# The first graph sum writes its fp32 cell counts to HBM, and the three later count sums read them back

## The chip, the cores and the metric

The kernel runs on one core of a Trainium2 chip. The metric is the device time of one execution in microseconds (us), lower is better. The engines are TensorE (PE in the rows; PEld is its weight load), VectorE (DVE), ScalarE (ACT), GpSimd (POOL) and SyncE (SP), beside 16 DMA engines that all queues share.

## The reference

Four pairs of layers update x, 3125 nodes by 256 features. Each pair has a graph layer over 50,000 edges and a feed-forward layer. What matters here are the sums over edges:

```python
# L0 graph layer: agg = segment_sum(x[src], dst); h = (1 + eps) * x + agg; three layers with batch norm, one without
# L1 graph layer: out = segment_sum(edge_vals[:, None] * (features @ kernel)[edge_col], edge_row) + bias
def sage(h, Wl, b, Wr):                                  # L2 graph layer, called twice
    agg = jax.ops.segment_sum(h[src], dst, num_segments=n) * inv_deg[:, None]
    return agg @ Wl.T + b + h @ Wr.T
# L3 graph layer: out = segment_sum(xt[src], tgt); out = out / (deg + 1.0)[:, None]
```

So there are five sums over the same graph: four with plain edge counts (L0, twice in L2, L3) and one with edge weights (L1). The L0 feed-forward layer picks two of 6 experts for each node. The L2 feed-forward layer begins with an attention over another list of 35,893 edges, which must be in the order of their targets.

## The kernel before, in words

**Phases.** The program is a row of phases. Within one each engine runs its own instructions and meets the others by semaphores; all engines meet in a barrier between two phases. So a phase lasts as long as its slowest engine.

**The sums are dense.** The graph is held in HBM as a matrix of 3125 by 3125 cells, cut for 125 partitions (128 rows with spares). A sum is a product of this matrix with the node rows on TensorE. `dense_sum` (L926) does one: `CELL_STEPS` cuts the cells into 32 steps, five for each of six chunks of 500 target nodes (2500 cells a partition each), and two for the last 125 targets. PSUM has room for two chunks, so chunk n may start when the sums of chunk n-2 were taken out.

**Two forms of it.** With two tables (`counts`), the cells are two uint16 tables `edge_counts0` and `edge_counts1`. SP loads a step of both into one of three buffers, VectorE adds them into fp32 (L1054) in one of two buffers, and TensorE multiplies from there. With one table, as in L1 (`edge_weights`, fp32), SP loads straight into one of five fp32 buffers and TensorE waits for the load alone; VectorE then only takes the sums of chunk n out, at step `CHUNK_END[n] + 2`, that is at steps 6, 11, 16, 21, 26 and 31 and after the last. VectorE walks through the 32 steps in program order in either form.

**Work beside a sum.** `beside` is a job that GpSimd runs in the phase. `chain_w` adds the edge weights into `edge_weights` by indirect transfers of one word per partition (L734), 98 windows of four transfers; a window starts when the window before it has landed. Its windows are dealt out to phases: 26 in the first sum, 5, 20, 21 and 5 in the four matrix layers behind it, 2, 2 and 2, and the remaining 15 (60 transfers) in the first experts (`L0f`, six experts). `order` sorts the attention's edges by two digits. For the second digit VectorE counts (L311), places (L344, L349, L354, L362) and casts the slots (L366) beside the first sum of L2 (`NumberingInSum`, the job `aside` of `dense_sum`); after that GpSimd may send the 281 columns (L374): 24 in that phase, 72, 36 and 36 in the three next ones, and the remaining 113 at the start of the second sum of L2. There `Reach` goes on: ScalarE loads the first edge of every lane, VectorE finds the lanes at step 20 (L550), GpSimd fetches 25 times (L533) and VectorE computes the ends at steps 27 to 29.

**NumberingInSum in steps.** Its arguments are the step at which counting begins, the step at which TensorE makes the prefix sums, and how many digits VectorE places between two yields. From the step after the prefix VectorE does one piece per step; what is left over is done in the last step:

```python
        if step == self.at + 1:
            self.order.starts(dve, self.st, self.k, self.ps)
            self.places = self.order.place(self.st, self.k, self.each)
        if self.places is not None:
            next(self.places, None)
        if step == len(CELL_STEPS) - 1:
            for _ in self.places:
                pass
```

With 3 digits a piece there are 27 pieces before the final one, with 4 there are 21.

## Time and profile before

| | us |
|---|---|
| median of 3 runs | 5250.41 |
| lowest and highest | 5244.6, 5260.72 |
| the profiled execution | 5263.19 |
| its span in the profile | 5261.4 |
| TensorE busy in it | 3277.4 |
| GpSimd busy | 2654.7 |
| VectorE busy | 1934.8 |
| ScalarE busy | 615.6 |

The profiled execution is 12.8 us slower than the median, and 1.8 us longer than its own span. No engine is busy for the whole span, because the phases have different limits; which engine ends a phase has to be read phase by phase.

### The profile page before, as it was taken

What the parts mean: (1) busy time and instruction counts of PE and PEld (TensorE: products, weight loads), DVE (VectorE), ACT (ScalarE), POOL (GpSimd) and SP (SyncE); (2) the same over time, 40 slices, a digit from 0 to 9 for tenths busy, and PEclk for the clock granted to TensorE, in tenths of its full rate; (3) what the DMA queues carried; (4) which work ended last, traced back from release to release, by engine and by line L of the source; (5) the groups of instructions that cost most, each with busy time, mean ns of one, the idle gap of its engine ahead of it and who ended that gap; (6) DMA issues with size and microseconds to landing.
All of it is one profiled execution on the core that took longest, in us unless ns stands there. A gap on an engine that the chain in (4) does not pass through costs nothing. (4 is left out here: it accounts for less than half of the span.)

```text
span 5261.4 us, 42582 instructions
## 1 busy us (share of the span) xinstructions
PE 3277.4 (62%) x14652; PEld 2363.1 (45%) x14652; DVE 1934.8 (37%) x3565; ACT 615.6 (12%) x1131; POOL 2654.7 (50%) x2030
## 2 busy tenths in 40 slices
PE   4523002998897195898989689860000967983990
PEld 3423000443345174786644367750000856872880
DVE  8956000323345564204768223431111025330005
ACT  0000000004444032001200000000000320001330
POOL 2877886666676664676100567637765022004005
PEclk9999999999998597999999899975555988986995
DMA  8223544542212285441044004411112653414773
GB/s 310 1 25 98 134 116 101 148 102 17 17 1 31 61 215 145 151 147 40 1 157 145 12 10 165 141 35 19 21 16 69 213 161 131 148 51 124 216 218 87
DMA packets 471090, 525.64 MB, mean 100 GB/s; under 512 B 253945, under 2 KB 395395, under 8 KB 460054
## 3 DMA queue, kind: packets, MB, share of 16 engines
q1 hardware_dynamic: 246374, 370.36, 21.7%
q0 software_dynamic: 183168, 46.88, 10.0%
q10 hardware_dynamic: 41392, 106.37, 5.3%
q8 instruction: 92, 1.51, 0.1%
q14 instruction: 64, 0.52, 0.0%
HBM read 379.43 MB, written 143.57 MB: 99 GB/s over the span
## 5 line engine op out<-in xcount | busy, mean ns | idle before, releaser
L374 POOL DMA_INDIRECT attention_edges_by_digit<-arena x562 | 603.1, 1073 | 631.4 <-DVEq L367 404.8
L734 POOL DMA_INDIRECT edge_weights<-arena x392 | 659.1, 1681 | 371.8 <-DMA edge_weights<-arena 208.3
L734 POOL DMA_INDIRECT edge_counts<-arena x392 | 633.7, 1617 | 225.7 <-issue 136.4
L1054 DVE TENSOR_TENSOR arena<-arena 128x2500 f32<-128x2500 uint16 (+2 forms) x128 | 346.0, 2703 | 575.8 <-PE L0g_sum_sum L989 183.1
L1847 POOL DMA_INDIRECT arena<-results_by_expert,arena x150 | 194.4, 1296 | 671.5 <-issue 427.3
L989 PE MATMUL L0g_sum_sum<-arena 125*128 125x500 f32 (+1 forms) x700 | 267.1, 542 | 418.4 <-DVE arena L1054 418.4
L1412 PE MATMUL L0g_mlp_out<-arena 128*128 128x500 f32 (+1 forms) x1008 | 385.7, 545 | 55.5 <-DVE arena L1366 42.9
L989 PEld LDWEIGHTS L0g_sum_sum<-arena 125*128 125x128 f32 x700 | 125.4, 191 | 555.7 <-DVE arena L1054 418.5
L2217 POOL DMA_INDIRECT arena<-gat_src_rows,arena x282 | 271.2, 962 | 163.9 <-issue 163.9
L1412 PEld LDWEIGHTS L0g_mlp_out<-arena 128*128 128x128 f32 x1008 | 182.2, 192 | 259.0 <-issue 246.2
L993 PE MATMUL L2g_sum_sum<-arena 125*125 125x256 f32 x1250 | 274.9, 384 | 33.2 <-DVE arena L1054 33.2
L993 PE MATMUL L3g_sum_sum<-arena 125*125 125x256 f32 x1250 | 273.0, 382 | 10.0 <-DVE arena L1054 10.0
L993 PE MATMUL L1g_sum_sum<-arena 125*125 125x256 f32 x1250 | 272.2, 381 | 10.4 <-DMA arena<-edge_weights 10.4
L989 PE MATMUL L2g_sum_sum<-arena 125*128 125x500 f32 (+1 forms) x700 | 266.4, 543 | 10.5 <-DVE arena L1054 10.5
L993 PEld LDWEIGHTS L2g_sum_sum<-arena 125*125 125x125 f32 x1250 | 237.7, 190 | 70.4 <-DVE arena L1054 34.0
L993 PEld LDWEIGHTS L3g_sum_sum<-arena 125*125 125x125 f32 x1250 | 236.6, 189 | 46.5 <-DVE arena L1054 10.4
L993 PEld LDWEIGHTS L1g_sum_sum<-arena 125*125 125x125 f32 x1250 | 236.0, 189 | 46.6 <-DMA arena<-edge_weights 10.8
L2255 PE MATMUL L2f_gat_sums_rows<-ident,arena 128*20 128x128 f32 x2 | 0.6, 404 | 403.4 <-DVEq L2317 403.4
L819 DVE TENSOR_TENSOR arena<-equal_t,arena 128x2048 bf16<-128x2048 f32 x98 | 223.9, 2285 | 6.2 <-DVE arena L837 5.2
L1620 POOL DMA_INDIRECT rows_by_expert<-arena x150 | 183.5, 1223 | 75.0 <-issue 54.8
L989 PEld LDWEIGHTS L2g_sum_sum<-arena 125*128 125x128 f32 x700 | 125.8, 191 | 150.5 <-issue 139.7
L1612 POOL IOTA arena<- 1x30 int32 (+2 forms) x3 | 0.4, 149 | 377.4 <-ACTq L141 373.7
(437 smaller groups left out, 5104.6 us busy)
## 6 DMA issues: line engine op xcount, KB each, us to landing
arena<-edge_counts SPq DMA_DIRECT2D x240, 625.0 KB, 5.0
arena<-in_L_ffn_w SPq DMA_DIRECT2D x84, 512.0 KB, 4.2
edge_weights<-arena ACTq DMA_DIRECT2D x25, 1562.5 KB, 5.4
edge_counts<-arena ACTq DMA_DIRECT2D x24, 1562.5 KB, 34.4
arena<-edge_weights SPq DMA_DIRECT2D x30, 1250.0 KB, 5.6
arena<-in_L_ffn_W SPq DMA_DIRECT2D x56, 512.0 KB, 4.1
arena<-rows_by_expert SPq DMA_DIRECT2D x98, 256.0 KB, 3.6
results_by_expert<-arena ACTq DMA_DIRECT2D x98, 256.0 KB, 4.2
```

Of the source, the lines that this page charges most:

```text
L374: pool.indirect_dma_start(table, bass.IndirectOffsetOnAxis(ap=self.slot[k][:, t:t + 1].bitcast(U32), axis=0), self.rec[k][:, t:t + 1], Non ...
L734: pool.indirect_dma_start(self.tables[k], bass.IndirectOffsetOnAxis(ap=self.idx[:, t:t + 1].bitcast(U32), axis=0), self.val[:, t:t + 1], N ...
L819: tt(eq[:, h, 0:WIN * WIN * LANES].rearrange("p (t f) -> p t f", t=WIN), across(ps_t[:, h, :], WIN), over(edges.idx_f[:, w * WIN:w * WIN + ...
L989: last = pe.matmul(ps[:, h, m, 0:cols], rows[:, s, m * LANES:(m + 1) * LANES], now[0:P, at:at + cols], start=start, stop=stop)
L993: last = pe.matmul(ps[0:P, h, j, 0:D], now[0:P, at + j * P:at + (j + 1) * P], rows[:, s, :], start=start, stop=stop)
L1054: dve.tensor_tensor(cells[:, k % n_f, 0:w], raw[:, k % n_raw, 0, 0:w], raw[:, k % n_raw, 1, 0:w], ALU.add).then_inc(converted, 1)
L1412: last = pe.matmul(ps[:, fo, 0:cols], w[:, k, fo * LANES:(fo + 1) * LANES], rhs[:, k, at:at + cols], start=(i == 0), stop=(i == len(parts) ...
L1612: pool.iota(index_i, pattern=[[1, tiles]], base=0, channel_multiplier=0).then_inc(set_, 1)
L1620: pool.indirect_dma_start(table, bass.IndirectOffsetOnAxis(ap=slots[:, i, t:t + 1].bitcast(U32), axis=0), y[:, t, :], None).then_inc(sent. ...
L1847: pool.indirect_dma_start(self.rows[:, t % RING, i, :], None, self.table, bass.IndirectOffsetOnAxis(ap=self.slots[:, i, t:t + 1].bitcast(U ...
L2217: pool.indirect_dma_start(to, None, table, bass.IndirectOffsetOnAxis(ap=at.bitcast(U32), axis=0))\
L2255: done = pe.transpose(ps[0:ROW, i * LANES:(i + 1) * LANES], last[:, i, :], c["ident"])
```

## The change

The first sum (`L0g_sum`) gets an argument `keep`: a third fp32 buffer, and after each conversion SP stores the converted step into a new fp32 table `edge_counts`. VectorE may overwrite a buffer when its store has landed, and SP waits at the end of the phase for all stores. The two sums of L2 and the one of L3 read this table in the form with one table. Six windows (24 transfers) of `chain_w` move from the first sum to the first experts. In L2's first sum the prefix moves from step 7 to step 5, a piece has 4 digits rather than 3, and GpSimd sends 90 columns rather than 24, which leaves 47 of 281 for the second sum.

```diff
 def dense_sum(nc, name, c, a, tables, rows, features=None, scale=None, into=None, inverse=None, bias=None, own=None,
-              beside=None, aside=None, stats=None):
+              beside=None, aside=None, stats=None, keep=None):
...
-    n_f = 2
+    n_f = 2 if keep is None else 3
+    kept_view = None if keep is None else keep.rearrange("(p f) o -> p (f o)", p=LANES)
...
+        kept = [ph.sem(f"cells_kept{h}") for h in range(n_f)] if keep is not None else None
...
+        def keep_cells(sp, k):
+            _, _, blocks, at, cols = CELL_STEPS[k]
+            n = blocks * cols
+            sp.dma_start(kept_view[:, at:at + n], cells[:, k % n_f, 0:n]).then_inc(kept[k % n_f], 16)
...
                     sp.dma_start(to, view[:, at:at + n]).then_inc(arrived[k % n_raw], 16)
+                if keep is not None and k >= n_raw:
+                    keep_cells(sp, k - n_raw)
+            if keep is not None:
+                for k in range(len(CELL_STEPS) - n_raw, len(CELL_STEPS)):
+                    sp.wait_ge(converted, k + 1)
+                    keep_cells(sp, k)
+                for h in range(n_f):
+                    sp.wait_ge(kept[h], 16 * len(range(h, len(CELL_STEPS), n_f)))
...
                         dve.wait_ge(used, k - n_f + 1)
+                        if keep is not None:
+                            dve.wait_ge(kept[k % n_f], 16 * (k // n_f))
...
+    adjacent_f = dram("edge_counts", (LANES * CELLS, 1))
...
-        dense_sum(nc, "L0g_sum", c, tmp(), adjacent, y, features=yt, own=eps1, beside=(chain_w, 26))
+        dense_sum(nc, "L0g_sum", c, tmp(), adjacent, y, features=yt, own=eps1, keep=adjacent_f, beside=(chain_w, 20))
...
-        dense_sum(nc, "L2g_sum1", c, Arena(arena, TMP_AT, ROW_AT), adjacent, y, features=agg_t, scale=inv_row,
-                  beside=(order, 1, 24), aside=NumberingInSum(order, 1, 0, 7, 3))
+        dense_sum(nc, "L2g_sum1", c, Arena(arena, TMP_AT, ROW_AT), [adjacent_f], y, features=agg_t, scale=inv_row,
+                  beside=(order, 1, 90), aside=NumberingInSum(order, 1, 0, 5, 4))
...
-        dense_sum(nc, "L2g_sum2", c, tmp(), adjacent, y, into=x, inverse=inv, beside=(reach,), aside=reach, stats=row_stats)
+        dense_sum(nc, "L2g_sum2", c, tmp(), [adjacent_f], y, into=x, inverse=inv, beside=(reach,), aside=reach, stats=row_stats)
...
-        dense_sum(nc, "L3g_sum", c, tmp(), adjacent, acc, into=x, inverse=inv, stats=row_stats)
+        dense_sum(nc, "L3g_sum", c, tmp(), [adjacent_f], acc, into=x, inverse=inv, stats=row_stats)
```

The next rows are VectorE's instructions in the order of the program, at the end of L2's first sum, before the change. `L2g_sum_sum` is the PSUM tensor of the sums; L1030 takes a chunk out of it, L1054 is the conversion, and L366 is the cast that lets GpSimd send.

```order
L1054 TENSOR_TENSOR arena<-arena 128x1500
L1030 TENSOR_TENSOR arena<-L2g_sum_sum,arena 128x500 x2
L362 TENSOR_REDUCE arena<-arena 128x140
L362 TENSOR_REDUCE arena<-arena 128x141
L365 TENSOR_TENSOR arena<-arena 128x281
L344 TENSOR_SCALAR arena<-arena,lane 128x281 x2
L349 SCALAR_TENSOR_TENSOR arena<-ones,arena 128x281 x2
L354 TENSOR_TENSOR arena<-arena 128x281 x2
L362 TENSOR_REDUCE arena<-arena 128x140
L362 TENSOR_REDUCE arena<-arena 128x141
L365 TENSOR_TENSOR arena<-arena 128x281
L366 CAST arena<-arena 128x281
```

And this is the same place in the changed program, where L1045 is the line that takes a chunk out. The first L1045 here is that of chunk 4 (step 26), the second that of chunk 5 (step 31).

```order
L1045 TENSOR_TENSOR arena<-L2g_sum_sum,arena 128x500 x2
L362 TENSOR_REDUCE arena<-arena 128x140
L362 TENSOR_REDUCE arena<-arena 128x141
L365 TENSOR_TENSOR arena<-arena 128x281
L366 CAST arena<-arena 128x281
L1045 TENSOR_TENSOR arena<-L2g_sum_sum,arena 128x500 x2
L1045 TENSOR_TENSOR arena<-L2g_sum_sum,arena 128x125 x2
```

The conversions are gone, and the cast has moved from behind the sums of chunk 5 to a place directly behind the sums of chunk 4.

The third excerpt is the difference on GpSimd: `edge_weights` are the transfers of `chain_w`, first in the first sum and then in the first experts, and `attention_edges_by_digit` those of `order`, in the first and then in the second sum of L2.

```order
-L734 DMA edge_weights<-arena 10000000x1 x104
+L734 DMA edge_weights<-arena 10000000x1 x80
...
-L734 DMA edge_weights<-arena 10000000x1 x60
+L734 DMA edge_weights<-arena 10000000x1 x84
...
-L374 DMA attention_edges_by_digit<-arena 35968x1 x24
+L374 DMA attention_edges_by_digit<-arena 35968x1 x90
...
-L374 DMA attention_edges_by_digit<-arena 35968x1 x113
+L374 DMA attention_edges_by_digit<-arena 35968x1 x47
```

In both places the total stays the same; 24 transfers go to a later phase and 66 to an earlier one.

## Rows read from the trace of the kernel before

**Rows 1.** The page, part 1: busy us, share of the span, instructions.

```profile
PE 3277.4 (62%) x14652; PEld 2363.1 (45%) x14652; DVE 1934.8 (37%) x3565; ACT 615.6 (12%) x1131; POOL 2654.7 (50%) x2030
```

**Rows 2.** Groups of instructions: busy us, mean ns | idle us before, and what ended it.

```profile
L1054 DVE TENSOR_TENSOR arena<-arena 128x2500 f32<-128x2500 uint16 (+2 forms) x128 | 346.0, 2703 | 575.8 <-PE L0g_sum_sum L989 183.1 <-PE L3g_sum_sum L993 165.6 <-PE L2g_sum_sum L993 132.3
L993 PE MATMUL L2g_sum_sum<-arena 125*125 125x256 f32 x1250 | 274.9, 384 | 33.2 <-DVE arena L1054 33.2
L993 PE MATMUL L3g_sum_sum<-arena 125*125 125x256 f32 x1250 | 273.0, 382 | 10.0 <-DVE arena L1054 10.0
L993 PE MATMUL L1g_sum_sum<-arena 125*125 125x256 f32 x1250 | 272.2, 381 | 10.4 <-DMA arena<-edge_weights 10.4
```

**Rows 3.** Stretches: us, busy of each engine, PE clock, DMA share, GB/s.

```profile
891.00:1171.00 280.00, 276.90 (x800) 136.99 (x800) 86.49 (x32) 6.33 (x12) 191.73 (x101) 1.00 0.52 138
2130.00:2420.00 290.00, 278.48 (x1279) 240.89 (x1278) 29.52 (x70) 1.69 (x5) 208.57 (x212) 0.98 0.41 139
```

**Rows 4.** GpSimd in order of time, first sum: start, us, [idle before].

```profile
886.77 1.55 POOL L734 DMA_INDIRECT edge_weights<-arena  x1 [20.06 <-issue]
...
901.43 1.56 POOL L734 DMA_INDIRECT edge_weights<-arena  x1 [5.96 <-DMA edge_weights<-arena]
...
996.32 1.55 POOL L734 DMA_INDIRECT edge_weights<-arena  x1 [1.83 <-DMA edge_weights<-arena]
...
1005.11 2.36 POOL L734 DMA_INDIRECT edge_weights<-arena  x1 [1.66 <-DMA edge_weights<-arena]
...
1166.44 1.55 POOL L734 DMA_INDIRECT edge_weights<-arena  x1 [1.73 <-DMA edge_weights<-arena]
...
1172.01 1.55 POOL L734 DMA_INDIRECT edge_weights<-arena  x1 [0.30 <-issue]
```

**Rows 5.** TensorE in order of time, the end of the first sum.

```profile
1165.67 5.52 PE L989 MATMUL L0g_sum_sum<-arena 125*128 125x125 f32 x48
```

**Rows 6.** GpSimd, then DMA queues in 30 to 110 us, while tables are cleared.

```profile
86.49 1.55 POOL L734 DMA_INDIRECT edge_counts<-arena  x1 [17.24 <-DMA edge_counts<-arena]
...
109.42 1.55 POOL L734 DMA_INDIRECT edge_counts<-arena  x1 [15.81 <-DMA edge_counts<-arena]
...
q10 hardware_dynamic: 3057, 32.25, 97.6%
```

**Rows 7.** GpSimd in order of time, the first experts and the phase behind them.

```profile
1835.12 1.61 POOL L734 DMA_INDIRECT edge_weights<-arena  x1 [5.01 <-issue]
...
1983.39 1.77 POOL L734 DMA_INDIRECT edge_weights<-arena  x1 [2.94 <-DMA edge_weights<-arena]
...
2045.79 1.27 POOL L1847 DMA_INDIRECT arena<-results_by_expert,arena  x1 [55.08 <-issue]
```

**Rows 8.** L2's first sum in order of time: TensorE, VectorE, GpSimd.

```profile
2720.54 204.44 PE L989 MATMUL L2g_sum_sum<-arena 125*128 125x500 f32 x560
...
2888.74 2.76 DVE L1054 TENSOR_TENSOR arena<-arena 128x2500 f32<-128x2500 uint16 x1 [1.64 <-PE L2g_sum_sum L989]
...
2897.14 2.76 DVE L1054 TENSOR_TENSOR arena<-arena 128x2500 f32<-128x2500 uint16 x1 [1.64 <-PE L2g_sum_sum L989]
...
2930.93 0.31 DVE L366 CAST arena<-arena 128x281 int32<-128x281 f32 x1
...
2931.57 0.96 POOL L374 DMA_INDIRECT attention_edges_by_digit<-arena  x1 [404.80 <-DVEq L367]
...
2960.60 0.96 POOL L374 DMA_INDIRECT attention_edges_by_digit<-arena  x1 [0.30 <-issue]
```

**Rows 9.** L2's second sum in order of time: GpSimd, VectorE, TensorE.

```profile
3186.60 3.47 POOL L374 DMA_INDIRECT attention_edges_by_digit<-arena  x1 [0.30 <-issue]
...
3186.47 2.76 DVE L1054 TENSOR_TENSOR arena<-arena 128x2500 f32<-128x2500 uint16 x1 [7.33 <-PE L2g_sum_sum L993]
3369.23 3.49 DVE L550 TENSOR_TENSOR arena<-arena,nodes_reach 125x3200 f32<-125x3200 f32 x1 [24.59 <-DMA arena<-attention_lanes_first]
...
3379.70 91.14 PE L993 MATMUL L2g_sum_sum<-arena 125*125 125x256 f32 x410 [20.67 <-DVE arena L1054]
```

## The prediction

> **What bounds the kernel now.** I read the page's busy times first: no engine is busy for more than 62% of the span [rows 1], so the phases have to be taken one by one. The groups of instructions come next. The three sums in the form with L993 keep TensorE busy for 274.9, 273.0 and 272.2 us [rows 2]. The last is that of L1, which has no conversion at all, and it is no faster than L3's, which has. So TensorE bounds these sums, and the conversions (346.0 us over 128 instructions) are done in its shadow: of the 575.8 us that VectorE idles before L1054 nearly all wait for TensorE. The stretches say the same for the first sum: TensorE is busy for 276.9 of 280 us [rows 3]. Only two things besides TensorE can matter: a wait of TensorE for a conversion that is late, and another engine that ends the phase. The groups show one of the former: in L2's second sum TensorE waited 33.2 us for L1054, where the start of a sum costs 10 [rows 2], and the order of time places most of the rest, 20.67 us before 3379.70 [rows 9]. For the latter I read the ends of the phases on GpSimd.
>
> **L2's second sum.** VectorE waited 24.59 us for the lanes [rows 9], because GpSimd had 113 columns to send first; the next conversion stood behind that wait and TensorE behind the conversion. The change removes both causes. TensorE no longer waits for VectorE in a step, and 66 columns less are sent. VectorE meets the lanes at step 20 right after the sums of chunk 2, about 15 of 32 steps in; 47 sends at 1.26 us are over long before. TensorE then needs 272.2 us as in L1 rather than 274.9: -20.7 - 2.7, I take -23. The end of this phase is TensorE's before and after.
>
> **L3's sum.** 273.0 becomes 272.2 [rows 2]: -1. The starts do not change, 10.4 us idle with a direct load against 10.0 with conversion.
>
> **L2's first sum.** This one ends late today. TensorE is done at 2720.54 + 204.44 = 2925.0, but the cast L366 comes at 2930.93 and GpSimd sends 24 columns from 2931.57 to 2960.60 + 0.96 = 2961.6, one per (2960.60 - 2931.57) / 23 = 1.262 us [rows 8]. So 36.6 us lie behind TensorE. After the change the cast stands directly behind the sums of chunk 4 (second excerpt of the order), and these wait for TensorE to end step 24. The conversion at 2888.74 waited for the end of step 26, a step is 2897.14 - 2888.74 = 8.40 us [rows 8], so step 24 ends at 2871.9. The sums of the chunk, two small reductions, an addition and the cast are about 3 us, and GpSimd starts at 2875.3. Its 90 sends take 90 x 1.262 = 113.6 us: with direct loads beside them GpSimd holds this pace, 208.57 us busy for 212 sends in L1 [rows 3]. They end at 2988.7, which is 27 us later than 2961.6: **+27**. The pieces themselves are not late, VectorE has no conversion between them any more; the waits for the chunks hold them. The three phases behind have their own columns as before, so nothing of the 27 comes back there; what comes back are the 66 sends of the second sum, and they are already in its -23.
>
> **The first experts.** Fifteen windows start from 1835.12 to 1983.39, (1983.39 - 1835.12) / 14 = 10.59 us each, and the next phase starts on GpSimd at 2045.79, after 55.08 us of idling [rows 7]. With six windows more the last one starts at 1835.12 + 20 x 10.59 = 2046.9, its issues take 7.1 us (four at 1.55 with 0.30 between) and it must land, about 2 us more: 2056. The phase ended some 2 us before 2045.79, so at 2043.8: **+12**. The 55.08 us of idling cover most of the six windows (63.5 us), and the rest with the last landing is what shows.
>
> **The first sum.** SP issues 32 more transfers, 40 MB of stores beside 40 MB of loads. Three costs. On the path of TensorE: VectorE must find load k landed and store k-3 landed. Both were issued three conversions earlier, 25 us at 8.40 us a step; 80 MB in 280 us is 286 GB/s, and the clearing transfers alone moved 32.25 MB in 80 us at a share of 97.6%, 403 GB/s [rows 6]. That fits, 0: the cover is those 25 us. Behind the last step: the last stores are issued after the last conversion, which is ready a step or two before TensorE ends, and so hidden too. If not, it is one landing, some 5 us. On GpSimd: a window now takes (1166.44 - 886.77) / 25 = 11.19 us, and the chain ends at 1172.01 + 1.55 = 1173.6 [rows 4] against TensorE's 1165.67 + 5.52 = 1171.2 [rows 5]; today it fits exactly. With 20 windows it fits as long as a window takes at most (1173.6 - 886.77 - 7.1) / 19 = 14.7 us. How long will it take beside stores? An undisturbed window takes 1005.11 - 996.32 = 8.79 us, the one in the first burst of loads 901.43 - 886.77 = 14.66 [rows 4], one amid clearing stores that fill the DMA engines 109.42 - 86.49 = 22.93 [rows 6]. Today's 11.19 holds 1.4 of stretched issues (1.90 us mean against 1.55, four times) [rows 3] and 1.0 of later landing. Doubling the latter gives 12.2, the lower bound. For the upper one I take the 14.1 us between 22.93 and 8.79 times 0.8 for the share of time and 0.55 for the mean packet (5, 5 and 10 KB against 12.5 KB), 6.2, and the 1.4: 16.4, which is (16.4 - 14.7) x 19 = +32. For today's loads the same reckoning (14.1 x 0.4 x 0.4) gives 2.3 where the trace has 1.0, so I lean to the lower half, 13 to 14.5, near the row of the burst: **0**, bounds -2 to +32.
>
> The stretched issues are told by the rows too: the send at 3186.60 takes 3.47 us while the conversion at 3186.47 runs, the usual one 0.96 [rows 9, 8]. The Trainium skill (SBUF — State Buffer, Who interferes with whom) says that a VectorE instruction with two SBUF inputs locks out a GpSimd instruction that reads SBUF; it would have the conversions of the first sum go on stretching the chain, and the sends of L2 run free. The rows agree. The same notes (DMA: Bandwidth & Descriptors, Queues, rings and completion order) say that each DMA engine goes round between its queues packet by packet. That speaks against this change, since each small element of the chain then waits for a store's packet; by it alone the window would come near the upper bound, 16.4 us. The landing waits of 17.24 and 15.81 us beside stores agree with it, the 1.83 and 1.66 beside today's loads much less.
>
> **The sum**, against the profiled 5263.2: 0 + 12 + 27 - 23 - 1 = +15, so 5278; the median of the runs shown is 12.8 lower, 5250.4 + 15 = 5265. The change pays twice for what it saves once: sends that were hidden under a sum in part now stand behind a sum.
>
> **Rivals.** (1) The chain becomes the end of the first sum. For it speaks the row amid the clears, against it that the engines are not full. At 16.4 us a window: 5265 + 32 = 5297. Chance 0.28. (2) The experts hide the 24 transfers: if a window falls to 9 us once VectorE's counting there is over, and landing is quick, the last one ends at 1983.39 + 6 x 9 + 9 = 2046, about +2; then 5255. Against it speaks that the issues alone are 7.4 us and the waits there 3 us. Chance 0.14. (3) Faster: the digits are numbered a chunk earlier, as VectorE has shed 86 us of conversions in L2's first sum. If GpSimd could start at the end of step 19, at 2830 + 3, the sends would end at 2947, 15 us before today; from 2848 on it is a gain. Then 27 turns into -15 and the total is -27, 5223. Against it stands the order of the instructions: the cast is behind the sums of chunk 4. A chance of 0.05; other gains, such as a faster TensorE without VectorE at its side, are excluded by L1's 272.2, so 0.03 for all. (4) The forecast, +8 to +20: 0.50.
>
> **How the numbers follow.** A measurement of this kernel tells about 0.3%, 16 us, from no change. The forecast lies on that edge: half of its 0.50 is above. Slower by more: 0.25 + 0.28 = 0.53; within: 0.25 + 0.14 = 0.39; faster: 0.08. The range runs from rival 2, a little below it, to rival 1, a little above: 5247 to 5302.
>
> **What would show it.** In the trace after: L2's first sum ends 60 to 65 us behind TensorE, with 90 sends at 1.26 us from a point right behind chunk 4; no stall of TensorE in L2's second sum; GpSimd's next phase after the first experts begins some 12 us after TensorE's end plus today's gap; windows of the chain of 12 to 14.5 us in the first sum, and GpSimd done near TensorE. It would be wrong if windows there pass 14.7 us, if conversions wait for a store, or if the first send comes before chunk 4 is taken out.

## The result, and the profile after

The changed kernel takes 5285.0 us (median of 8 runs, 5272.8 to 5293.6), the kernel before 5249.8 us (8 runs, 5240.7 to 5260.7): ratio 1.0066, 95% interval 1.0050 to 1.0081. So it is slower by 26 to 43 us. The profiled execution of the changed kernel took 5284.4 us, at its median, with a span of 5282.6 us; that is 21.2 us over the span of before, whose profiled execution was 13 us slower than its own median. The two numbers, 21 and 35, are taken up under the granted clock below.

The groups of instructions of the changed kernel that answer to [rows 2]:

```profile
L1008 PE MATMUL L1g_sum_sum<-arena 125*125 125x256 f32 x1250 | 272.3, 382 | 10.1 <-DMA arena<-edge_weights 10.1
L1008 PE MATMUL L2g_sum_sum<-arena 125*125 125x256 f32 x1250 | 272.1, 381 | 6.3 <-DMA arena<-edge_counts 6.3
L1008 PE MATMUL L3g_sum_sum<-arena 125*125 125x256 f32 x1250 | 272.0, 381 | 7.2 <-DMA arena<-edge_counts 7.2
```

The stall of 33.2 us in L2's second sum is gone (6.3, less than a usual start), and the busy times went from 274.9 and 273.0 to the 272 us of L1. Stretches of the changed kernel, the first over the same part of the first sum as in [rows 3], then its middle:

```profile
core 0: us, PE busy (x) PEld busy (x) DVE busy (x) ACT busy (x) POOL busy (x), PEclk, DMA share, GB/s
891.00:1171.00 280.00, 277.16 (x800) 137.13 (x800) 85.77 (x32) 6.76 (x14) 138.84 (x73) 1.00 0.89 280
960.00:1140.00 180.00, 180.00 (x478) 85.18 (x477) 56.62 (x21) 4.22 (x8) 83.30 (x43) 1.00 0.93 288
```

TensorE is not disturbed (277.16 us busy against 276.90). The DMA engines went from a share of 0.52 at 138 GB/s to 0.89 at 280. GpSimd in order of time, the chain in the first sum, then in the experts and up to the phase behind them, then the sends of L2's first sum; these answer to [rows 4, 7, 8]:

```profile
885.73 1.55 POOL L734 DMA_INDIRECT edge_weights<-arena  x1 [18.47 <-issue]
...
1050.70 1.55 POOL L734 DMA_INDIRECT edge_weights<-arena  x1 [8.81 <-DMA edge_weights<-arena]
...
1067.78 1.55 POOL L734 DMA_INDIRECT edge_weights<-arena  x1 [9.13 <-DMA edge_weights<-arena]
...
1173.82 1.55 POOL L734 DMA_INDIRECT edge_weights<-arena  x1 [1.73 <-DMA edge_weights<-arena]
...
1179.40 1.55 POOL L734 DMA_INDIRECT edge_weights<-arena  x1 [0.30 <-issue]
1187.73 1.55 POOL L734 DMA_INDIRECT edge_weights<-arena  x1 [6.78 <-SPq L141]
...
1842.85 1.61 POOL L734 DMA_INDIRECT edge_weights<-arena  x1 [5.31 <-issue]
...
2050.30 1.54 POOL L734 DMA_INDIRECT edge_weights<-arena  x1 [1.64 <-DMA edge_weights<-arena]
...
2055.85 1.55 POOL L734 DMA_INDIRECT edge_weights<-arena  x1 [0.30 <-issue]
2071.11 1.27 POOL L1864 DMA_INDIRECT arena<-results_by_expert,arena  x1 [13.71 <-issue]
...
2898.10 0.95 POOL L374 DMA_INDIRECT attention_edges_by_digit<-arena  x1 [343.30 <-DVEq L367]
...
3010.44 0.96 POOL L374 DMA_INDIRECT attention_edges_by_digit<-arena  x1 [0.30 <-issue]
3020.48 0.96 POOL L374 DMA_INDIRECT attention_edges_by_digit<-arena  x1 [9.08 <-SPq L141]
```

A window took 17.08 us in the middle of the first sum, most of the difference in the 9.13 us of waiting for its landing, and (1173.82 - 885.73) / 19 = 15.16 us on the mean. GpSimd is done at 1180.95, TensorE was at 1170.2. In the experts, windows of (2050.30 - 1842.85) / 20 = 10.37 us run until 2057.4, TensorE was done at 2039.5. VectorE in the same order, the place where the numbering ends:

```profile
2894.96 1.27 DVE L1045 TENSOR_TENSOR arena<-L2g_sum_sum,arena 128x500 f32<-128x500 f32 x2 [21.25 <-PE L2g_sum_sum L1004]
...
2897.46 0.31 DVE L366 CAST arena<-arena 128x281 int32<-128x281 f32 x1
```

**Where the 21 us are.** I followed the start of each phase through both traces, that is the end of the barrier ahead of it, which SP's first load follows by 0.1 us. What each phase adds to the distance between them:

| phase | predicted | in the traces |
|---|---|---|
| L0's sum | 0 | +7.4 |
| first experts | +12 | +17.9 |
| L2's first sum | +27 | +28.5 |
| L2's second sum | -23 | -27.2 |
| L3's sum | -1 | -3.5 |
| all other phases | 0 | -1.9 |
| sum | +15 | +21.2 |

### The profile page after: what moved, and what is told of

It reads as the page before. It is cut to its first block and busy times, and to the rows that moved or that the text cites. A ratio compares the mean times of both kernels' runs of the same rounds, so it can differ in the third digit from the quotient of the medians.

```text
span 5282.6 us, 42352 instructions
## 1 busy us (share of the span) xinstructions
PE 3269.2 (62%) x14652; PEld 2360.7 (45%) x14652; DVE 1677.8 (32%) x3469; ACT 613.4 (12%) x1131; POOL 2584.8 (49%) x2030
## 3 DMA queue, kind: packets, MB, share of 16 engines
q8 instruction: 92, 1.51, 0.1%
## 5 line engine op out<-in xcount | busy, mean ns | idle before, releaser
L734 POOL DMA_INDIRECT edge_weights<-arena x392 | 648.2, 1653 | 447.1 <-DMA edge_weights<-arena 285.6
L374 POOL DMA_INDIRECT attention_edges_by_digit<-arena x562 | 555.5, 988 | 576.5 <-DVEq L367 343.3
L1008 PE MATMUL L1g_sum_sum<-arena 125*125 125x256 f32 x1250 | 272.3, 382 | 10.1 <-DMA arena<-edge_weights 10.1
L1008 PE MATMUL L2g_sum_sum<-arena 125*125 125x256 f32 x1250 | 272.1, 381 | 6.3 <-DMA arena<-edge_counts 6.3
```

The source lines that it names most:

```text
L374: pool.indirect_dma_start(table, bass.IndirectOffsetOnAxis(ap=self.slot[k][:, t:t + 1].bitcast(U32), axis=0), self.rec[k][:, t:t + 1], Non ...
L734: pool.indirect_dma_start(self.tables[k], bass.IndirectOffsetOnAxis(ap=self.idx[:, t:t + 1].bitcast(U32), axis=0), self.val[:, t:t + 1], N ...
L1008: last = pe.matmul(ps[0:P, h, j, 0:D], now[0:P, at + j * P:at + (j + 1) * P], rows[:, s, :], start=start, stop=stop)
```

## The experiments

All times are medians, and ratios go against runs of the kernel before on the same chip: 5254.3 us for the four kernels that move the chain, only store, or send 24; 5253.2 for the numbering alone, the stores in L2's first sum, the same with 22 and 19 windows, and the half packets; 5246.8 for the two closes and the bias row; 5247.7 for half of the bytes.

### Only the chain is moved

```diff
-        dense_sum(nc, "L0g_sum", c, tmp(), adjacent, y, features=yt, own=eps1, beside=(chain_w, 26))
+        dense_sum(nc, "L0g_sum", c, tmp(), adjacent, y, features=yt, own=eps1, beside=(chain_w, 20))
```

> The kernel before with one edit: the first sum runs 20 windows of the chain of edge weights beside it instead of 26, so that the first experts run 21 instead of 15. No stores, no other sum changed. Theory (the experts end on GpSimd once they carry 21 windows, and the close of the phase behind GpSimd's last transfer is some 6 us longer than I took): the phase behind the experts starts 15 to 20 us later, the first sum loses at most the 2.5 us by which GpSimd is over TensorE in it, in all +12 to +18 us against before, some 5264. Rival (the prediction's +12 for the experts was right, and what is more comes from the change's other parts): +9 to +12, some 5260. Rival (the experts hide the transfers): 0.

5266.8 us, ratio 1.0029 (1.0019 to 1.0039), +12.5 to the median beside it. By the traces that is the sum of two larger parts: the phase behind the first sum starts 8 us earlier, the one behind the experts 11 us later, so the experts alone cost +20. That is about the size which the theory gave them, and the rivals with +12 or 0 for the experts are out. The theory missed the first sum, where I had given at most 2.5 us, and that the total still lies in its range is luck. The reason for the first sum: in the kernel before GpSimd's last transfer comes 2.4 us behind TensorE, but the next phase's first instruction (SP's load) comes 6.3 us behind that, at 1179.90. Here GpSimd is idle long before, and SP, in order of time, goes on 1 us after TensorE:

```profile
1165.11 5.52 PE L989 MATMUL L0g_sum_sum<-arena 125*128 125x125 f32 x48
1170.67 0.43 ACT L1016 COPY arena<-L0g_sum_sum 128x125 f32<-128x125 f32 x2 [10.55 <-PE L0g_sum_sum L989]
1171.65 0.39 SPq L1399 DMA_DIRECT2D arena<-in_L_gnn_W  x1
```

So a phase that GpSimd ends with transfers has a close of its own, and the kernel before already paid for it.

### The stores alone, with 26 windows and with 20

The first kernel is the one before with `keep=adjacent_f` in the first sum, with the third buffer and the stores that come with it, and nothing else; the second has 20 windows as well. In both, the later sums convert for themselves.

```diff
-        dense_sum(nc, "L0g_sum", c, tmp(), adjacent, y, features=yt, own=eps1, beside=(chain_w, 26))
+        dense_sum(nc, "L0g_sum", c, tmp(), adjacent, y, features=yt, own=eps1, keep=adjacent_f, beside=(chain_w, 26))
...
+        dense_sum(nc, "L0g_sum", c, tmp(), adjacent, y, features=yt, own=eps1, keep=adjacent_f, beside=(chain_w, 20))
```

> The kernel before with the stores of the first sum alone: the third fp32 buffer and the 32 stores of converted cells, with 26 windows of the chain beside it as before and 15 in the experts; all later sums convert for themselves, so nothing reads what is stored. Theory (a window's landing waits for packets of stores, and a window takes 14.9 us on the mean while they run, 17.3 in the middle of the sum): GpSimd needs 6 windows more than in the changed kernel; TensorE is done by then and with it the loads and stores, so these take 8.8 us each: the first sum ends some 8 + 6 x 8.8 = 60 us later than before, in all +60, 5310. Rival (a window beside stores is near 12 us, and the changed kernel's late end is chance): +15 to +20. Rival (stores cost TensorE as well): over +70.

> The changed kernel without the readers: the first sum stores its cells and runs 20 windows, the experts 21, and the later sums convert the two count tables themselves, with the digits numbered and sent as before (prefix at step 7, 3 digits a piece, 24 sends). So this is all that the change pays ahead of L1. Theory: the first sum +7 (GpSimd ends it, 9 us behind TensorE instead of 2), the experts +19 less nothing, together +24 to +28, some 5275. Rival (stores raise the time of later phases too, for instance through the position of the tables): over +30. Rival (both are noise of single profiles): within 10 us of the kernel before.

With 26 windows 5321.7 us, ratio 1.0122 (1.0108 to 1.0137), +67. TensorE ends the sum at 1170.9 as ever, GpSimd's last transfer ends at 1235.0, and the phase behind starts 61.5 us later than in the kernel before, as the theory worked out. With 20 windows 5290.4 us, ratio 1.0064 (1.0052 to 1.0076), +36, of which the trace shows 6.0 us in the first sum and 19.3 in the experts, near the changed kernel's 7.4 and 17.9. That is more than the 24 to 28 of the theory, and by the number it is the rival's "over +30". But up to the layer norm behind L2's second sum the trace shows 28.6 us, 28.2 of them there before L1, so the later phases did not get dearer; the rest is not placed, but for 3 us in that norm, whose clock is taken up below. Against the kernel that only moves the chain, which starts the matrix layer at 1175.7, this one starts it at 1190.5: the stores cost the first sum 14.8 us (11 to 19 over the five traces with this first sum, which start the layer at 1186.7 to 1194.7), and the six windows that left it hid 8 of them. The cost is the chain's, not TensorE's.

### Half of the bytes, and packets of half the size

The first of these two kernels is the last one (20 windows, later sums convert), which stores only the first half of each step's columns; nobody reads the table. The second is the changed kernel with each store cut in two.

```diff
-            sp.dma_start(kept_view[:, at:at + n], cells[:, k % n_f, 0:n]).then_inc(kept[k % n_f], 16)
+            sp.dma_start(kept_view[:, at:at + n // 2], cells[:, k % n_f, 0:n // 2]).then_inc(kept[k % n_f], 16)
```

> The kernel that stores in L0's sum, runs 20 windows there and converts in all later sums, with the second half of every step's columns not stored: 32 stores of half the bytes (20 MB instead of 40; nobody reads the table). Theory (the chain waits because the DMA engines are full, share 0.94 at 288 GB/s from 960 to 1140 us with windows of 17.6 us; without stores 0.54 at 150 GB/s with windows of 11.3): with 60 MB the share is some 0.75 and the wait falls by more than half, a window takes 12 to 13.5 us, GpSimd is done before TensorE, and the matrix layer behind the sum starts where it starts without stores, 15 us earlier than with all bytes, in all 5275. Rival (the wait comes with each store, whatever its size): windows of 16 us or more and the sum ends 5 us earlier at most.

```diff
-            sp.dma_start(kept_view[:, at:at + n], cells[:, k % n_f, 0:n]).then_inc(kept[k % n_f], 16)
+            for q in range(2):
+                lo, hi = q * n // 2, (q + 1) * n // 2
+                sp.dma_start(kept_view[:, at + lo:at + hi], cells[:, k % n_f, lo:hi]).then_inc(kept[k % n_f], 16)
...
-                    sp.wait_ge(kept[h], 16 * len(range(h, len(CELL_STEPS), n_f)))
+                    sp.wait_ge(kept[h], 32 * len(range(h, len(CELL_STEPS), n_f)))
...
-                            dve.wait_ge(kept[k % n_f], 16 * (k // n_f))
+                            dve.wait_ge(kept[k % n_f], 32 * (k // n_f))
```

> The changed kernel with each store of L0's sum cut into two of half the columns, so 5 KB a row instead of 10 KB, the same bytes. Theory (the chain waits because the DMA engines are full: their share of busy time is 0.89 to 1.02 there): the windows of the middle stay at 17 us, the sum ends as in the changed kernel, 0 (within 5 us). Rival (a small element waits for one packet of a store, by its size): windows fall to some 15 us, GpSimd ends before TensorE, and the sum is 10 to 15 us shorter, 5272.

Half of the bytes: 5258.6 us, ratio 1.0018 (1.0009 to 1.0027), and the matrix layer starts at 1174.5, where it starts without stores. Its stretch in the middle of the sum, with GpSimd in order of time (first and last window):

```profile
960.00:1140.00 180.00, 180.00 (x478) 85.06 (x477) 56.05 (x21) 4.22 (x8) 105.11 (x56) 1.00 0.77 212
```

```profile
885.68 1.55 POOL L734 DMA_INDIRECT edge_weights<-arena  x1 [19.12 <-issue]
...
1142.75 1.93 POOL L734 DMA_INDIRECT edge_weights<-arena  x1 [1.83 <-DMA edge_weights<-arena]
```

(1142.75 - 885.68) / 19 = 13.53 us a window on the mean, at a share of 0.77 in the middle. The theory had 12 to 13.5 and 0.75. But hardly a window is near the mean. Waits for a landing, GpSimd in order of time:

```profile
1047.78 1.92 POOL L734 DMA_INDIRECT edge_weights<-arena  x1 [2.23 <-DMA edge_weights<-arena]
...
1073.73 1.55 POOL L734 DMA_INDIRECT edge_weights<-arena  x1 [7.25 <-DMA edge_weights<-arena]
```

They come in two kinds. In the kernel before 18 of 25 waits are 1.6 to 2.0 us and 7 are 4.4 to 6.0; here 8 of 19 are 1.8 to 2.5 and 11 are 5.4 to 7.5; in the changed kernel the first 15 of 19 are all 5.7 to 9.2. So the rival, that a wait comes with each store whatever its size, is half right: a window with a long wait still takes 14.8 to 17.1 us, and what half of the bytes brings is mostly that fewer windows have one. The median is lower than its 5275: the first sum gives the 15 us, and 12 more by the traces are a layer norm whose clock differs (below). Half the packet, same bytes: 5275.2 us, ratio 1.0043 (1.0028 to 1.0057). The interval overlaps that of the changed kernel, but the median is 10 us lower and near the rival's 5272, so the time does not decide and the trace has to. The same stretch:

```profile
960.00:1140.00 180.00, 180.00 (x477) 85.08 (x476) 57.65 (x21) 4.22 (x8) 84.50 (x44) 1.00 0.95 288
```

GpSimd issues 44 transfers in these 180 us, the changed kernel 43, with half the bytes 56, without stores (kernel before) 66. The matrix layer starts at 1187.6 here; five kernels whose first sum is that of the changed kernel give 1186.7 to 1194.7, so this is inside their spread. The windows take 14.93 us on the mean against 15.16; the prediction's factor for the mean packet would have made them 14.1 x 0.9 x 0.15 = 1.9 shorter. So by these runs what counts is for how much of the time the bytes fill the engines, and not the size of a store's rows. The Trainium skill (DMA: Bandwidth & Descriptors, Queues, rings and completion order) says that each DMA engine goes round between its queues packet by packet; by it alone a store packet of half the size would have given back part of the wait, and the trace does not show that.

### The changed kernel with 24 sends

```diff
-                  beside=(order, 1, 90), aside=NumberingInSum(order, 1, 0, 5, 4))
+                  beside=(order, 1, 24), aside=NumberingInSum(order, 1, 0, 5, 4))
```

> The changed kernel with 24 sends in L2's first sum instead of 90, and so 113 in the second. Theory (the cast comes 27.5 us before TensorE ends, 24 sends at 1.26 us are 30 us, so the sum ends with TensorE; in the second sum the 113 sends take 143 us and the lanes are there before VectorE asks at step 20, and TensorE waits for nobody in the form with one table): the first sum ends 60 us earlier than in the changed kernel, the second as there, in all -58 to -62 against it, some 5225, which is some 25 us under the kernel before. Rival (the 113 sends delay the lanes and with them the end of the second sum, as they did before): the gain there shrinks to 35 to 40 us, 5248. Rival (close of a phase grows with the number of transfers in it, so it moves to the second sum): the second sum's close some 3 us longer.

5215.4 us, ratio 0.9930 (0.9916 to 0.9943): 70 us under the changed kernel and 39 under the one before. The last send comes at 2925.12 and is over before TensorE, and the next phase starts 72 us earlier than in the changed kernel. 2 of them were there before the sum began; the others are the 63 us by which the sends stood behind TensorE, and the close of nearly 8 behind them against 1 behind TensorE. The close I had left out of the 58 to 62. The second sum has 113 sends again and no stall (8.8 us of idling ahead of it, 272.3 us busy). So +28.5 and -27.2 were not two sides of one trade: sending early paid for nothing, since with one table TensorE does not wait for a VectorE that waits for the lanes.

### The numbering alone

```diff
-                  beside=(order, 1, 24), aside=NumberingInSum(order, 1, 0, 7, 3))
+                  beside=(order, 1, 24), aside=NumberingInSum(order, 1, 0, 5, 4))
```

> The kernel before with one edit: in L2's first sum the prefix at step 5 and 4 digits a piece, with 24 sends as before. Nothing is stored, every sum converts. Theory (the cast moves from behind chunk 5 to behind chunk 4, some 27 us ahead of TensorE's end; 24 sends take 30 us, some 5 to 8 us more where a conversion runs beside them; the phase then closes within 8 us of TensorE): the sum ends 27 to 33 us earlier, in all -27 to -33 against before, 5223. Rival (with conversions between the pieces VectorE is late, and the cast slips behind the last conversions): 0 to -15. Rival (longer pieces delay conversions and TensorE stalls): the gain shrinks by that stall.

5228.1 us, ratio 0.9959 (0.9945 to 0.9973), -25 to the median beside it, a little short of the theory's 27 to 33. VectorE and GpSimd in order of time:

```profile
2890.16 0.31 DVE L366 CAST arena<-arena 128x281 int32<-128x281 f32 x1
2890.80 0.96 POOL L374 DMA_INDIRECT attention_edges_by_digit<-arena  x1 [363.11 <-DVEq L367]
...
2925.46 0.95 POOL L374 DMA_INDIRECT attention_edges_by_digit<-arena  x1 [0.30 <-issue]
2933.21 0.96 POOL L374 DMA_INDIRECT attention_edges_by_digit<-arena  x1 [6.80 <-SPq L141]
```

The 24 sends take 34.66 / 23 = 1.51 us each, for some are stretched by conversions, and end ahead of TensorE (2931.1). L2's hidden layer starts 32.1 us earlier than before, so in the trace the theory holds. TensorE's stall in the second sum is still there (34.7 us before L1054).

### The stores in L2's first sum

```diff
-    n_f = 2 if keep is None else 3
+    n_f = 2
...
-        dense_sum(nc, "L0g_sum", c, tmp(), adjacent, y, features=yt, own=eps1, keep=adjacent_f, beside=(chain_w, 20))
+        dense_sum(nc, "L0g_sum", c, tmp(), adjacent, y, features=yt, own=eps1, beside=(chain_w, 26))
...
-        dense_sum(nc, "L2g_sum1", c, Arena(arena, TMP_AT, ROW_AT), [adjacent_f], y, features=agg_t, scale=inv_row,
-                  beside=(order, 1, 90), aside=NumberingInSum(order, 1, 0, 5, 4))
+        dense_sum(nc, "L2g_sum1", c, Arena(arena, TMP_AT, ROW_AT), adjacent, y, features=agg_t, scale=inv_row, keep=adjacent_f,
+                  beside=(order, 1, 24), aside=NumberingInSum(order, 1, 0, 5, 4))
```

> The changed kernel with the stores in another sum: L0's sum is as before (no stores, 26 windows, 15 in the experts), L2's first sum converts and stores its cells (two fp32 buffers, not three, since the digits' work takes the room) and sends 24 with the new numbering; L2's second and L3's sum read the stored table. Theory (stores hurt only the chain, and there is no chain in L2's first sum; a store lands in 11 us and its buffer is wanted two steps, 17 us, later): first sum of L2 -27 to -33, second -23 and 6 of a faster start, L3 -5, nothing lost, in all -60 to -67 against before, 5190. Rival (with two buffers conversions wait for stores and TensorE for conversions): a stall of TensorE in L2's first sum eats 20 or more of it. Rival (the stores delay the sends): the sum ends with GpSimd some 10 us late.

5188.2 us, ratio 0.9879 (0.9863 to 0.9896), -65, inside the theory's range. A stretch of L2's first sum, then the groups of TensorE:

```profile
2670.00:2890.00 220.00, 215.94 (x511) 97.44 (x510) 190.78 (x285) 0.00 (x0) 0.00 (x0) 0.98 0.87 297
```

```profile
L1004 PE MATMUL L2g_sum_sum<-arena 125*128 125x500 f32 (+1 forms) x700 | 267.7, 545 | 9.9 <-DVE arena L1071 9.9
...
L1008 PE MATMUL L2g_sum_sum<-arena 125*125 125x256 f32 x1250 | 271.6, 381 | 7.4 <-DMA arena<-edge_counts 7.4
```

The DMA engines are nearly as full as they are in the changed first sum (0.87 against 0.89), and TensorE (267.7 us, 9.9 idle) has the same figures as with the numbering alone, even with two buffers. The phase is 32.9 us shorter than in the kernel before, with the numbering alone 32.8: the same stores are free where no chain of small transfers waits for each landing. VectorE still waits 22.57 us for the lanes in the second sum; TensorE does not.

### The same with 22 and 19 windows

```diff
-        dense_sum(nc, "L0g_sum", c, tmp(), adjacent, y, features=yt, own=eps1, beside=(chain_w, 26))
+        dense_sum(nc, "L0g_sum", c, tmp(), adjacent, y, features=yt, own=eps1, beside=(chain_w, 22))
```

> As the kernel with the stores in L2's first sum, but 22 windows of the chain in L0's sum and 19 in the experts instead of 26 and 15. Theory (GpSimd ends L0's sum 8 us late in the kernel before, for its last transfer is behind TensorE and the close of the phase takes 6.3 us more; the experts have 49 us between the last landing and their end, of which the close takes 10 to 12, so 19 windows of 10.4 us just fit): 8 us less than that kernel, 5182. Rival (19 windows already end the experts): the 8 us are given back there, the same time.

5183.5 us, ratio 0.9868 (0.9851 to 0.9884), the lowest time of this study: 70 us under the kernel before and about 100 under the changed one. Against 26 and 15 windows the first sum gives back 8 us and the experts take about 4 (first PE instruction there to the next phase's: 242.1 us against 238.5). GpSimd still ends the experts. TensorE's last instruction there, then the end of the chain and GpSimd's first instruction of the next phase:

```profile
2024.23 1.97 PE L1751 MATMUL L0f_o<-arena 128*128 128x256 f32 x8 [0.61 <-issue]
```

```profile
2027.06 1.55 POOL L734 DMA_INDIRECT edge_weights<-arena  x1 [0.30 <-issue]
2041.53 1.27 POOL L1864 DMA_INDIRECT arena<-results_by_expert,arena  x1 [12.93 <-issue]
```

So both expectations are half right. 24 and 17 windows may be better still, an estimate from these rows; that was not run.

### The close of a phase behind GpSimd's transfers

The changed kernel with 60, and with 150 sends in L2's first sum.

```diff
-                  beside=(order, 1, 90), aside=NumberingInSum(order, 1, 0, 5, 4))
+                  beside=(order, 1, 60), aside=NumberingInSum(order, 1, 0, 5, 4))
...
+                  beside=(order, 1, 150), aside=NumberingInSum(order, 1, 0, 5, 4))
```

> The changed kernel with 60 sends in L2's first sum instead of 90 (and so 77 in the second). The question is the time from the end of GpSimd's last send to the first instruction of the next phase: 2.4 us behind 24 sends (kernel before), 7.7 us behind 90 (changed kernel). Theory (it grows with the number of transfers that GpSimd issued in a row, 0.08 us each): 5.3 us here. Rival (it is a constant of the form with one table, such as its code or the state of the loads): 7.7 us again. The last send comes at 2898 + 60 x 1.26 = 2974, so the next phase starts near 2980, 39 us earlier than in the changed kernel.

> The changed kernel with 150 sends in L2's first sum (the phases behind it send what is left of the 281). Theory (0.08 us for each transfer issued in a row): the close takes 12 to 13 us behind the last send, the next phase starts near 2898 + 189 + 12.5 = 3100. Rival (it levels off, as with a queue of limited length): 7 to 8 us.

One execution each, 5231.0 and 5348.4 us. Last send and SP's first instruction of the next phase, in order of time, with 60 and then with 150:

```profile
2969.41 0.96 POOL L374 DMA_INDIRECT attention_edges_by_digit<-arena  x1 [0.30 <-issue]
2975.57 0.39 SPq L1416 DMA_DIRECT2D arena<-in_L_gnn_W1l  x1
```

```profile
3090.45 0.96 POOL L374 DMA_INDIRECT attention_edges_by_digit<-arena  x1 [0.30 <-issue]
3094.73 0.39 SPq L1416 DMA_DIRECT2D arena<-in_L_gnn_W1l  x1
```

The close is 2.4 us behind 24 sends, 5.2 behind 60, 7.7 behind 90, and 3.3 behind 150. The line through the first three misses the fourth by 9 us, and a level of 7 to 8 misses it by 4, so both expectations for 150 fail. The rows of line L141, which ends a block, tell what the close is: GpSimd's last instruction there is a DRAIN, whose start is on record while a dozen sends are still to be issued. With 24 (kernel before), 60, 90 (changed kernel) and 150 sends, duration in ns and start in us:

```profile
L141 POOLq DRAIN  x1: 17300/17300/17300, 2946.4 to 2946.4; - x1
...
L141 POOLq DRAIN  x1: 20079/20079/20079, 2955.3 to 2955.3; - x1
...
L141 POOLq DRAIN  x1: 22539/22539/22539, 2996.3 to 2996.3; - x1
...
L141 POOLq DRAIN  x1: 18204/18204/18204, 3076.3 to 3076.3; - x1
```

They end 0.2 us ahead of SP's first instruction, and 2.2, 5.0, 7.4 and 3.1 us behind the last send. No packet of a send starts later than 0.8 us behind it, so the DRAIN does not last for their moving. The form of the sum is not the cause: the changed kernel with 24 sends has 2.2 as well. Other phases give the same picture, 8 sends 1.5, 36 sends 3.0, 72 sends 5.9, 212 sends 8.1, and transfers of the chain 20 with 2.2, 80 with 4.7, 104 with 6.1, 136 with 2.5. So it rises by some 0.08 us a send up to 90, is low again at 150, and high at 212. Why it falls back stays open.

### The bias row behind the first cells

The kernel with 22 and 19 windows, and in L1's sum:

```diff
-            if bias is not None:
-                sp.dma_start(bias[0], bias[1].unsqueeze(0).to_broadcast([P, D])).then_inc(loaded, 16)
             for k, (_, _, blocks, at, cols) in enumerate(CELL_STEPS):
+                if bias is not None and k == 1:
+                    sp.dma_start(bias[0], bias[1].unsqueeze(0).to_broadcast([P, D])).then_inc(loaded, 16)
```

> The kernel with the stores in L2's first sum and 22 and 19 windows, with one more edit: in L1's sum SP issues the load of the bias row (a row of 256 values to 125 partitions) behind the first step of cells and not ahead of it. Theory (the bias load is what makes L1's sum start 10.3 us after TensorE's last work where the other sums that load directly start after 6.3 to 8.7): the idle time ahead of L1's sum falls to 7 us, in all -3, which the timing cannot tell from nothing, but the profile shows. Rival (the start depends on the table or on the phase ahead, not on the bias): 10.3 again.

```profile
L1008 PE MATMUL L1g_sum_sum<-arena 125*125 125x256 f32 x1250 | 272.6, 381 | 6.9 <-DMA arena<-edge_weights 6.9
```

The idle time ahead of L1's sum fell from 10.3 to 6.9 us, as the theory had it. The time, 5187.9 us (ratio 0.9881, 0.9860 to 0.9902), is the same as without the edit within its interval.

## Why the prediction was right or wrong

The changed kernel was forecast at 5265 and took 5285, inside the range of 5247 to 5302, and slower by more than 16 us, which had 0.53. But +35 by the medians lies beyond the +8 to +20 of the forecast itself. The largest terms had the right mechanism. Four steps were off. That the traces differ from the forecast sum by 6 us only is luck in part, for misses of opposite sign cancel: +7.4, +5.9 and +1.5 against -4.2, -2.5 and -1.9.

**The first sum, forecast 0, measured +7.4.** The step that failed is "80 MB in 280 us is 286 GB/s, and the clearing transfers alone moved ... 403 GB/s. That fits", and with it "the engines are not full". The yardstick was that of another kind of transfer. The sum's own row [rows 3] had it: 138 GB/s at a share of 0.52 is 265 GB/s at a full share. The trace after shows 288 GB/s at 0.93. The stores themselves did fit, conversions waited for none of them, and TensorE lost nothing; the chain did not. Its windows took 15.16 us against the 13 to 14.5 that I leaned to and the 14.7 that were the limit: (15.16 - 14.7) x 19 = 8.7, and the close was 1.0 us shorter than before. The reckoning for today's loads that made me lean low used a share of 0.4, where the row has 0.52. With that it gives 2.9 us against the trace's 1.0, nearly threefold, and was a weak reason to lean either way. Rival 1 was the mechanism, at a quarter of its price of 32, since behind the last store the windows fall to 9 us; in the middle of the sum they took 17.08, more than its 16.4. What it costs to have no cover there is shown by the kernel with 26 windows, +61.5. The bounds of -2 and +32 held. The +7.4 itself is one trace: the five with this first sum give 2.4 to 11.0.

**The first experts, forecast +12, measured +17.9.** The windows went as forecast, a little faster (10.37 us against 10.59, which is -4.4 over twenty). The step that failed is "it must land, about 2 us more". GpSimd behind its last issue, which ended at 2057.40:

```profile
L141 POOLq COMPARE_BRANCH  x1: 41/41/41, 2064.1 to 2064.1; - x1
L141 POOLq DRAIN  x1: 4452/4452/4452, 2064.3 to 2064.3; - x1
```

It waited for the last landing until 2064.1, 6.7 us, and then came a DRAIN of 4.45 us, so the next phase began 11.6 us behind the last issue (SP's load at 2068.97), and 11.5 and 11.6 in two other kernels that do the same. With 11.5 to the end of the barrier in place of the 2, 12 - 4.4 + 9.5 is 17, which is the measured one but for some tenths in the starts of the two phases. The kernel before had both terms too, hidden under the experts: the last issue ended at 1990.71, the landing was waited for until 2001.6, and a DRAIN followed:

```profile
L141 POOLq DRAIN  x1: 4942/4942/4942, 2001.8 to 2001.8; - x1
```

The 1.6 to 3 us that a window waits were not the measure for the last one.

**L2's first sum, forecast +27, measured +28.5.** The cast came right behind chunk 4, the 90 sends took (3010.44 - 2898.10) / 89 = 1.262 us each. Two things of equal size that I did not have cancel: the sum starts 3.6 us sooner with a direct load, and the close, GpSimd's DRAIN, is 7.7 us rather than 2.4, +5.2. 27 - 3.6 + 5.2 = 28.6.

**The starts of the sums, forecast 0.** The step was "The starts do not change, 10.4 us idle with a direct load against 10.0 with conversion". L1's row was the only one with a direct load, and its 10.4 us hold the load of a bias row that no other sum has; moved behind the first cells, it gives 6.9. So for L2's second sum TensorE's idling and work fell by 29.7 us where -23 was forecast (33.2 + 274.9 became 6.3 + 272.1); -27.2 of it stands between the starts of the phases, for the idling begins in the phase ahead. L3's got -3.5 instead of -1.

Of the forecasts for the trace, the sends at 1.26 us, the vanished stall and GpSimd's late end of L2's first sum came true (63 us behind TensorE, 3011.4 against 2948.0). One of its own signs of being wrong came too: in the first sum windows passed 14.7 us. Rival 2, the experts hiding the transfers, and rival 3, a cast before chunk 4, did not occur. "The change pays twice for what it saves once" holds for the sends: 24 instead of 90 give 70 us back. But it did not say what was free for the taking, the numbering (-25 alone), and the readers of the table (-27.2 and -3.5), which ask for no early sends at all.

The Trainium skill (SBUF — State Buffer, Who interferes with whom) says that a VectorE instruction with two inputs in SBUF contends with a GpSimd instruction that reads SBUF. By that rule the sends run free beside direct loads, and they did, 1.262 us each; beside conversions they were stretched, 1.51 us on the mean in the kernel with the numbering alone. The same section infers that `tensor_tensor` does not hold up the generation of a DMA's descriptors. The send of 3.47 us that began 0.13 us behind a conversion of 2.76 us [rows 9], where the usual one takes 0.96, speaks against that, and so do all 25 sends that begin during a conversion in the kernel with the numbering alone: 1.64 to 3.48 us.

**21 us by the profiles, 35 by the medians.** Behind L2's second sum lies a layer norm that takes 21.0 to 21.5 us up to the attention in eight of the fourteen profiles and 30.4 to 33.8 in six. Two stretches in it, of the kernel before and of the one that only moves the chain:

```profile
3490.00:3500.00 10.00, 10.00 (x51) 10.00 (x49) 2.54 (x12) 2.79 (x6) 0.00 (x0) 0.50 0.08 11
```

```profile
3492.00:3500.00 8.00, 8.00 (x77) 8.00 (x76) 5.95 (x25) 3.17 (x6) 0.00 (x0) 1.00 0.13 17
```

TensorE has the same matmuls to do there, 51 in 10 us at the lower level of its clock (0.50 granted, 1.2 GHz) and 77 in 8 us at the higher one, 2.4 GHz; in both it had been idle for 5 us between the sum and the norm. That costs 9 to 12 us. The profiled executions of the kernel before and of the changed one both have the low clock. The kernel before without it would take 5263.2 - 10 = 5253, near its median of 5250, while the changed kernel's median is the time of its profile with it. So some 10 of the 14 us between the two reckonings would be explained if the low clock there is common in the changed kernel and rare in the one before. That is argued from the totals, not shown: each kernel has one profile, and why the clock falls in some is open.

## What to carry to other kernels

Hide bulk transfers beside an engine that computes, not beside a chain that waits for each small landing: the same 40 MB cost nothing in one sum and 14.8 us, or 61.5 without room behind them, in another (one trace; 11 to 19 over five); and reckon how full the DMA engines get from the GB/s and share of that same stretch, not from a cleaner kind of transfer. When a wait goes away because its consumer changed form, look whether the work that was moved early to shorten it is still worth moving. And give a phase that GpSimd's transfers end a close of its own, 2 to 12 us here, read from the last issue to the next phase's first instruction: the DRAIN at the end of the block (1.5 to 8.1 us), and the last landing where it is waited for.

## What was not expected of the hardware

- What the DMA engines move at a full share, an estimate by dividing the rate by the share, depends on the mix: 265 GB/s for loads of counts beside the chain (138 at 0.52), 310 with the stores as well (288 at 0.93), 341 without the chain (297 at 0.87), and 413 for clearing stores (403 at 97.6%) [rows 3, 6].
- The wait for a landing is short or long, 1.6 to 2.6 us or 4.4 to 9.2, and the traffic sets how often it is long: windows of 11.19 us on the mean with a share of 0.52 over the sum, 13.53 with 0.73, 15.16 with 0.89, and 17.1 in the middle of the last, at 0.93.
- GpSimd's DRAIN behind sends is not monotone in their number: the close is 2.4, 5.2, 7.7 and 3.3 us for 24, 60, 90 and 150.
- The experts' work on TensorE, from its first instruction to its last, took 199.6 to 203.2 us in the four kernels with 15 windows beside it and 194.1 to 197.7 in the ten with 19 or 21, at granted clocks of 0.94 to 0.97 against 0.96 to 0.98. The kernels with more work on GpSimd were the faster ones there; the clocks overlap, and the cause is open.
